# Front of the last stage's first chunk issued beside attention's last group

### Which function is being tuned?

```python
x = layernorm(x + attention(x))
q = (x @ Wq).reshape(b, t, 2, 4, 64)
sim = einsum('btphn,hkpn->pbthk', q, keys)              # 64 keys per half
sc, ix = top_k(sim, 8)
all_sc = sc[0][..., :, None] + sc[1][..., None, :]      # 8 x 8 sums
scores, pk = top_k(all_sc.reshape(b, t, 4, 64), 8)      # idx: the chosen of 512 experts
w = silu(einsum('btd,bthkd->bthk', x, down_embed[idx])) * softmax(scores)
experts = einsum('bthk,bthkd->btd', w, up_embed[idx])
mlp = silu(x @ Wg + bg) * (x @ Wu + bu) @ Wd + bd
out = layernorm(x + mlp + experts)
```

### What does the change do?

The front of chunk 0 (`weigh`, `sum`, variance, norm, `turn`, `sim`, top-8, candidates, thresholds, and the sums `S` of tiles 0 and 1) is issued inside attention's last two groups: GpSimd's and ScalarE's parts before the last group or in it, TensorE's at score steps 0, 5, 8, 10, 12 and 14 of the last group, VectorE's after its own work on attention. For it the loads of the softmax sums and of attention's output move into the two groups before the last, and the reciprocal moves among group 14's row maxima. The tiles that are now needed in both blocks share SBUF with `vaug`, `qs`, `Qx` and `Kx`. The last stage has lists of its own for the beginning and the end (in `hid0:0` the number behind the colon is the chunk), and the list of the middle rounds has some steps exchanged. In the diff, declarations, semaphores and the call sites of `rounds` are left out.

```diff
@@ -79,6 +80,7 @@
 X_SLOTS = 3
 VG_AT = 41
+RCP_AT = 24
...
-PE_ORDER = ("sim2+1 hid0+1 mix3-1 sum+2 out2-1 hid1+1 out3-1 sim3+1 hid2+1 exp0+1 exp1+1 mix0 turn+2 exp2+1 "
-             "mix1 exp3+1 out0 hid3+1 mix2 sim0+2 out1 sim1+2").split()
-ACT_ORDER = ("cs2+1 g0+1 g1+1 e4 sq-1 sp+2 cs3+1 e5 g2+1 d0+1 d1+1 e6 x0+1 xt+2 l0+1 e7 d2+1 d3+1 g3+1 e0+1 "
+PE_ORDER = ("sim2+1 hid0+1 mix3-1 sum+2 out2-1 hid1+1 out3-1 sim3+1 exp0+1 exp1+1 hid2+1 mix0 turn+2 mix1 "
+             "exp2+1 exp3+1 out0 hid3+1 mix2 sim0+2 out1 sim1+2").split()
+ACT_ORDER = ("cs2+1 g0+1 g1+1 e4 sq-1 sp+2 cs3+1 e5 d0+1 d1+1 g2+1 e6 x0+1 xt+2 l0+1 e7 d2+1 d3+1 g3+1 e0+1 "
              "x1+1 cs0+2 cs1+2 e1+1 l1+1 e2+1 e3+1").split()
-DVE_ORDER = ("h1+1 m4 j0 j1 top2+1 norm+2 m5 t0+1 w0 top3+1 h2+1 den0+1 fin-1 m6 j2 m7 w1 h3+1 t1+1 j3 m0+1 "
-             "den1+1 w2 top0+2 m1+1 m2+1 top1+2 w3 m3+1 h0+2").split()
+DVE_ORDER = ("h1+1 j0 m4 j1 top2+1 m5 t0+1 norm+2 w0 top3+1 h2+1 den0+1 fin-1 m6 j2 m7 w1 h3+1 t1+1 j3 m0+1 "
+             "top0+2 den1+1 w2 m1+1 m2+1 top1+2 w3 m3+1 h0+2").split()
 POOL_ORDER = ("low0 add2-1 s2 cand1 nb0 add3-1 low1 weigh+2 s3 nb1 s0+1 add0 add1 pow-1 cand0+1 rstd+2 s1+1").split()
-FIRST_ROUND, LAST_ROUND = -2, CHUNKS
+
+
+SUM_AT, TURN_AT, SIM_AT, S_AT = 0, 5, (8, 10, 12, 14), (8, 8)
+
+BEGIN = {
+    "PE": ("hid0:0 sum:1 hid1:0 hid2:0 exp0:0 exp1:0 turn:1 exp2:0 exp3:0 hid3:0 sim0:1 sim1:1 sum:2 sim2:1 "
+           "hid0:1 hid1:1 sim3:1 exp0:1 exp1:1 mix0:0 turn:2 hid2:1 exp2:1 mix1:0 exp3:1 out0:0 hid3:1 "
+           "mix2:0 sim0:2 out1:0 sim1:2").split(),
+    "ACT": ("g0:0 g1:0 sp:1 g2:0 d0:0 d1:0 x0:0 xt:1 l0:0 d2:0 d3:0 g3:0 e0:0 x1:0 cs0:1 cs1:1 e1:0 l1:0 e2:0 "
+           "cs2:1 e3:0 g0:1 g1:1 e4:0 sp:2 cs3:1 e5:0 d0:1 d1:1 g2:1 e6:0 x0:1 xt:2 l0:1 e7:0 d2:1 d3:1 g3:1 "
+           "e0:1 x1:1 cs0:2 cs1:2 e1:1 e2:1 l1:1 e3:1").split(),
+    "DVE": ("h0:0 h1:0 norm:1 h2:0 den0:0 h3:0 m0:0 den1:0 top0:1 m1:0 m2:0 top1:1 m3:0 h0:1 h1:1 m4:0 j0:0 "
+           "j1:0 top2:1 norm:2 t0:1 top3:1 m5:0 w0:0 h2:1 den0:1 m6:0 j2:0 m7:0 w1:0 h3:1 t1:1 j3:0 m0:1 "
+           "den1:1 top0:2 w2:0 m1:1 m2:1 top1:2 w3:0 m3:1 h0:2").split(),
+    "POOL": ("weigh:1 s2:0 rstd:1 low0:0 low1:0 weigh:2 nb0:0 s3:0 s0:1 add0:0 nb1:0 add1:0 cand0:1 rstd:2 "
+           "s1:1").split(),
+}
+END = {
+    "PE": ("sim2:7 hid0:7 mix3:5 out2:5 hid1:7 out3:5 exp0:7 sim3:7 hid2:7 exp1:7 mix0:6 exp2:7 mix1:6 "
+           "hid3:7 out0:6 exp3:7 mix2:6 out1:6 mix3:6 out2:6 out3:6 mix0:7 mix1:7 out0:7 mix2:7 out1:7 "
+           "mix3:7 out2:7 out3:7").split(),
+    "ACT": ("cs2:7 g0:7 g1:7 e4:6 sq:5 d0:7 e5:6 cs3:7 g2:7 d1:7 e6:6 x0:7 e7:6 l0:7 d2:7 g3:7 d3:7 e0:7 x1:7 "
+           "e1:7 l1:7 e2:7 e3:7 e4:7 e5:7 sq:6 e6:7 e7:7 sq:7").split(),
+    "DVE": ("m4:6 h1:7 j0:6 j1:6 top2:7 m5:6 t0:7 top3:7 h2:7 w0:6 den0:7 fin:5 m6:6 j2:6 m7:6 w1:6 h3:7 t1:7 "
+           "j3:6 m0:7 w2:6 den1:7 m1:7 m2:7 w3:6 m3:7 m4:7 j0:7 j1:7 m5:7 w0:7 m6:7 j2:7 fin:6 m7:7 w1:7 "
+           "j3:7 w2:7 w3:7 fin:7").split(),
+    "POOL": ("low0:6 add2:5 s2:6 cand1:6 nb0:6 add3:5 low1:6 s3:6 nb1:6 s0:7 add0:6 add1:6 pow:5 cand0:7 s1:7 "
+           "s2:7 low0:7 add2:6 cand1:7 nb0:7 add3:6 low1:7 s3:7 nb1:7 add0:7 add1:7 pow:6 add2:7 add3:7 "
+           "pow:7").split(),
+}
+FULL_ROUNDS = range(1, CHUNKS - 2)
...
-def rounds(order):
-
-    for c in range(FIRST_ROUND, LAST_ROUND + 1):
+    at = next((i for i, ch in enumerate(rest) if ch in "+-:"), len(rest))
+    return name, int(rest[:at]) if at else None, int(rest[at:].strip(":")) if at < len(rest) else 0
+
+
+def rounds(engine, order):
+
+    for word in BEGIN[engine]:
+        name, part, c = step_of(word)
+        yield name, c, part
+    for c in FULL_ROUNDS:
         for word in order:
             name, part, ahead = step_of(word)
-            if 0 <= c + ahead < CHUNKS:
-                yield name, c + ahead, part
+            yield name, c + ahead, part
+    for word in END[engine]:
+        name, part, c = step_of(word)
+        yield name, c, part
...
+
+
+        QK = sb("QK", [P, 2 * GH * SEQ])
+        Qx, Kx = [QK[:, GH * SEQ * w:GH * SEQ * (w + 1)].bitcast(BF16).rearrange("p (u h t) -> p u h t", u=2, h=GH)
+                  for w in range(2)]
+        S, = pieces(QK, (TPC, RH, NEXP))
+
+        front = sb("front", [P, QS * PARTS * CHUNK])
+        qs = front[:].bitcast(BF16).rearrange("p (n w s t) -> p n w s t", n=QS, w=2, s=PARTS)
...
@@ -649,21 +710,32 @@
                         for u in range(2):
                             group(2 * i + u, u, True)
                     group(GROUPS - 4, 0, True)
-                    group(GROUPS - 3, 1, False)
-                    group(GROUPS - 2, 0, False)
-
+
+                    n = GROUPS - 3
+                    sp.wait_ge(s_ready, SPG * n + ONE)
+                    load_parts(sp, Qa[:, 0], Ka[:, 0], bass.ds(n + 1, 1), sop_loaded[0])
                     for half in range(2):
                         sp.wait_ge(o_stored[half], 16 * HG * (BATCH - 1) + ONE)
-                    for b in range(BATCH - 1):
+                    for b in range(BATCH - 2):
                         load_dens(sp, b)
-                    store_o(GROUPS - 1, 0)
-
+                    store_o(n, 0)
+                    m_rows(n + 1, 0, bass.ds(n + 1, 1))
+                    load_dens(sp, BATCH - 2)
+                    store_o(n, 1)
+
+                    n = GROUPS - 2
                     sp.wait_ge(rcp_made, 1)
                     sp.dma_start(r_scr[0:BATCH - 1].rearrange("b p t -> p b t"),
                                  dn[:, 0:BATCH - 1, :]).then_inc(rcp_stored, 16)
+                    sp.wait_ge(s_ready, SPG * n + ONE)
+                    load_parts(sp, Qa[:, 1], Ka[:, 1], bass.ds(n + 1, 1), sop_loaded[1])
                     sp.wait_ge(rcp_stored, 16)
                     for c in range(2):
                         load_att(sp, c)
+                    store_o(n, 0)
+                    m_rows(n + 1, 1, bass.ds(n + 1, 1))
+                    store_o(n, 1)
+                    store_o(GROUPS - 1, 0)
                     store_o(GROUPS - 1, 1)
                 @block.gpsimd
...
@@ -677,17 +749,35 @@
                     pool.memset(Qa[:], 0.0).then_inc(pads_made, 1)
                     pool.memset(Ka[:], 1.0).then_inc(pads_made, 1)
-                    def group(n):
+                    def early_sums(t):
+                        pool.wait_ge(sim0_copied, t + 1)
+                        for g in range(2):
+                            heads = sim[:, t, :].rearrange("p (w h k) -> p w h k", w=2, h=RH)[:, :, 2 * g:2 * g + 2, :]
+                            pool.tensor_tensor(S[:, t, 2 * g:2 * g + 2, :].rearrange("p h (x y) -> p h x y", x=XIN),
+                                               heads[:, 0, :, 0:XIN].unsqueeze(3).broadcast_to([P, 2, XIN, NK]),
+                                               heads[:, 1].unsqueeze(2).broadcast_to([P, 2, XIN, NK]),
+                                               ALU.add).then_inc(s_made, 1)
+
+                    def group(n, last=False):
                         for r, k in enumerate(DIAG_UNITS):
                             step = UNITS[k][1][1][3]
                             for hh in range(GH):
+                                for t in range(len(S_AT)):
+                                    if last and S_AT[t] == GH * r + hh:
+                                        early_sums(t)
                                 wait_alone(pool, exp_done, SPG * n + GH * k + hh + 1 + FREE, pads_made)
                                 diag = probs[:, k % 2, hh, 0:2 * step].rearrange("p (a c) -> p a c", a=2)[:, :, 0:P]
                                 pool.affine_select(out=diag, in_=diag, compare_op=ALU.is_ge, fill=0.0, base=0,
                                                    pattern=[[0, 2], [1, P]], channel_multiplier=-1).then_inc(masked, 1)
-                    with pool.Fori(0, GROUPS) as n:
+                    with pool.Fori(0, GROUPS - 1) as n:
                         group(n)
+                    pool.wait_ge(att_loaded[0], 32)
+                    pool.wait_ge(v_staged, 2 + GROUPS)
+                    pool.tensor_tensor(attnT[:, 0, :], attO[:, 0, :], rcpB[:, 0, :], ALU.mult).then_inc(attnT_ready, 1)
+                    pool.wait_ge(var_ready, 1)
+                    pool.tensor_tensor(rstd[:, 0, 0, :], veps[:, 0, 0, :], mhalf[:], ALU.pow).then_inc(rstd_ready, 1)
+                    group(GROUPS - 1, True)
...
-                            if e == COPY_AT[1] and not isinstance(n, int):
+                            if e == COPY_AT[1] and (not isinstance(n, int) or n > 0):
                                 copy_out(n - 1, 1)
...
@@ -717,8 +807,19 @@
                                            ACT.Exp, scale=SM_SCALE).then_inc(exp_done, 1)
                     group(0)
-                    with act.Fori(1, GROUPS) as n:
+                    with act.Fori(1, GROUPS - 1) as n:
                         group(n)
```

(135 more changed lines are left out.)

### What does the profiler show before the change?

One profiled execution on the slowest core, in us unless ns is written; L12 is line 12 of the kernel. 1 busy time (PEld: TensorE's weight loads), 2 busy tenths in 40 slices (PEclk: granted clock), 3 DMA queues, 4 the chain that ended last, 5 costly groups with the idle time before them and its releaser, 6 DMA issues. The chain is left out here.

```text
span 828.8 us, 17377 instructions
## 1 busy us (share of the span) xinstructions
PE 724.1 (87%) x4345; PEld 329.7 (40%) x4345; DVE 668.9 (81%) x2273; ACT 567.9 (69%) x926; POOL 410.3 (50%) x500
## 2 busy tenths in 40 slices
PE   5758999999999999999999998688779789798675
PEld 3422233332333333333333332243557456465465
DVE  5979999898998998989989991147877888778794
ACT  4720377666775776667666768659798987998872
POOL 7881122131123112211222133259999998999982
PEclk9985799999999999999999999989999997998997
DMA  6984536444643563355336321201001101000000
GB/s 180 281 211 108 116 73 143 107 89 93 141 99 74 114 140 72 93 123 124 87 74 142 85 64 39 95 17 37 1 2 39 39 1 39 16 24 14 1 13 26
DMA packets 58954, 67.05 MB, mean 81 GB/s; under 512 B 15488, under 2 KB 33536, under 8 KB 58880
## 3 DMA queue, kind: packets, MB, share of 16 engines
q1 hardware_dynamic: 53120, 62.35, 31.4%
q10 hardware_dynamic: 5184, 2.36, 1.0%
q0 software_dynamic: 576, 1.57, 0.7%
HBM read 46.73 MB, written 19.53 MB: 80 GB/s over the span
## 5 line engine op out<-in xcount | busy, mean ns | idle before, releaser
L715 ACT ACTIVATE probs<-ps 128x384 f32<-128x384 f32 (+2 forms) x384 | 291.2, 809 | 174.1 <-PE ps L769 171.9
L686 POOL TENSOR_SCALAR_AFFINE_SELECT probs<-probs 128x256 f32<-128x256 f32 x256 | 102.8, 406 | 362.0 <-ACT probs L715 359.5
L737 PE MATMUL ps<-Kx,Qx 128*128 128x512 bf16 (+3 forms) x768 | 230.8, 346 | 22.3 <-DVE mx L829 11.6
L825 DVE CUSTOM_DVE_ANT_0 junk<-ps,tri 128x256 bf16<-128x256 f32 (+3 forms) x512 | 228.6, 487 | 20.4 <-PE ps L737 17.1
L769 PE MATMUL ps<-Qa,Ka 128*128 128x512 bf16 (+3 forms) x768 | 179.4, 328 | 3.2 <-ACT probs L715 2.9
L829 DVE TENSOR_REDUCE mx<-ps 128x1 f32<-128x512 f32 x256 | 162.0, 680 | 17.4 <-issue 11.5
L755 PE MATMUL ps<-probs,Vg 128*9 128x512 f32 (+3 forms) x1536 | 153.4, 488 | 0.3 <-POOL probs L686 0.3
L737 PEld LDWEIGHTS ps<-Kx,Qx 128*128 128x128 bf16 x768 | 69.4, 97 | 211.5 <-DVE mx L825 84.8
L977 POOL TENSOR_TENSOR S<-sim 128x1024 f32<-128x1024 f32 x64 | 122.9, 1939 | 4.8 <-ACT sim L1076 4.8
L1259 DVE SCALAR_TENSOR_TENSOR A<-S,T,ps 128x511 f32<-128x511 f32 x128 | 89.9, 739 | 2.3 <-ACT ps L1087 1.6
L1087 ACT ACTIVATE ps<-S,nb 128x512 f32<-128x512 f32 x128 | 83.1, 682 | 12.5 <-DVE A L1259 11.9
(11 more groups left out here) (116 smaller groups left out, 827.6 us busy)
## 6 DMA issues: line engine op xcount, KB each, us to landing
Qx<-q_scr SPq DMA_DIRECT2D x48, 192.0 KB
Kx<-k_scr SPq DMA_DIRECT2D x48, 192.0 KB
Qa<-q_scr SPq DMA_DIRECT2D x48, 192.0 KB
Ka<-k_scr SPq DMA_DIRECT2D x48, 192.0 KB
o_scr<-Os SPq DMA_DIRECT2D x32, 256.0 KB, 2.1
q_scr<-qs SPq DMA_DIRECT2D x34, 128.0 KB, 3.4
k_scr<-qs SPq DMA_DIRECT2D x18, 128.0 KB, 3.7
xin<-in_L_attn_x_dram ACTq DMA_DIRECT2D x8, 256.0 KB, 4.4
```

The source lines that it names most:

```text
L686: pool.affine_select(out=diag, in_=diag, compare_op=ALU.is_ge, fill=0.0, base=0, pattern=[[0, 2], [1, P]], channel_multiplier=-1).then_inc ...
L715: act.activation(probs[:, k % 2, hh, 0:width], ps[:, bank:bank + 2, :].rearrange("p a c -> p (a c)")[:, 0:width], ACT.Exp, scale=SM_SCALE) ...
L737: pe.matmul(ps[:, X_BANK + f % X_SLOTS, 0:c1 - c0], Qx[:, u, hh, P * i:P * (i + 1)], Kx[:, u, hh, c0:c1], start=True, stop=True).then_inc( ...
L825: dve.tensor_tensor_reduce(out=junk[:, f % 4, 0:w], in0=src, in1=tri[:, CHUNK - w:CHUNK], scale=1.0, scalar=-BIG, op0=ALU.add, op1=ALU.max ...
```

### How fast was the old version?

| what | before |
|---|---|
| median of 3 runs (lowest to highest) | 830.46 us (830.42 to 831.88) |
| the profiled execution | 830.56 us, span 828.8 us |
| TensorE busy | 724.1 us, 87% of the span |
| VectorE busy | 668.9 us, 81% |
| ScalarE busy | 567.9 us, 69% |
| GpSimd busy | 410.3 us, 50% |
| exponentials of attention (line 715, ScalarE, 384) | 291.2 us |
| key sums `S` (line 977, GpSimd, 64) | 122.9 us |
| exponentials of the last stage (line 1087, ScalarE, 128) | 83.1 us |

### What happened to the run time?

Run time went down by 1.1%.

The changed kernel takes 821.81 us (median of 4 runs, 820.33 to 823.41) against 830.44 us; the ratio is 0.9891, 95% interval [0.9872, 0.9910]: faster by 8.6 us. The profiled execution took 822.99 us with a span of 821.3 us.

What follows compares the result with a forecast made beforehand. The prediction took the latency of chunk 0's front to bound the kernel between attention and the last stage. About 16 us removed, less 7 to 8 us given back, leaves 8, plus 0.5 us from exchanged steps: 822 us, range 816 to 828.

Steps and rivals of the forecast that it cites:

- 16 us gained in the gap between attention and the last stage: Between attention's last products and the last stage's first exponential: moving chunk 0's front steps out removes about 16 of 32.8 us.
- 7 to 8 us given back inside attention: In attention's last two groups: reciprocal, later loads and added TensorE work together cost 7 to 8 us, leaving 8 gained.
- 0.5 us gained by the exchanged steps: In the last stage's middle rounds and end: the exchanged steps count as 0.5 us.
- one steady round of 33.7 us: In the last stage: work repeats about every 33.7 us per chunk, so the gap's loss should come off the end.
- 17 us had been forecast to stay: Before the first exponential: one key sum, chunk 1's weighing, softmax, activations with table loads and a load wait keep 17 us.
- the reload of the maxima at about 508.5 us: In the queue before the last group: Qa loads move from 501 to about 508.5 us, landing after the first scores' 508.52.
- the group's start 4 to 6 us late: In attention's last group: exponentials start 4 to 6 us late, from later Qa loads and ScalarE waiting for the projection.
- some 4 us of added TensorE work: In attention's last group, which has few gaps: transposes and similarities add some 4 us of TensorE work.
- 1.5 us for the reciprocal: In group 14's maxima: the moved reciprocal, 2.55 us long, holds TensorE's ring for about 1.5 us.
- The side named as the way to a slower kernel: Last group waits another 8 us for attention loads, middle rounds each lose 0.5 us: 833 us; chance of slower 0.07.

### Why the total was right and two of its terms were wrong

The time was forecast at 822 us, 816 to 828, and is 821.81 us. The forecast added 16 us gained in the gap between attention and the last stage, 7 to 8 us given back inside attention, and 0.5 us gained by the exchanged steps. The first term held; the other two were far off, in opposite directions, so that the total came out by luck.

- **The main cause of the measured gain is the middle lists, through TensorE's clock.** The forecast booked all exchanged steps, of the middle and of the end, at 0.5 us. Put alone on the kernel before, the new lists for the middle rounds gave 826.07 us (ratio 0.9918, interval 0.9902 to 0.9935); with them put back to the old ones in the changed kernel, 829.31 us remained (0.9964). Before, three of five rounds took 33.6 to 35.6 us and two took 32.4 us with the same list. In the long ones the granted clock fell to 1.2 GHz; in the longest, an expert product took 2.05 us in place of 1.02, and GpSimd, otherwise nearly full, waited 2.44 us. The four profiled kernels with the old middle lists and nothing in TensorE's gaps have 20 such rounds: the clock falls in all 12 of 33.6 us or more and in none of the 8 of 32.4 us.

  The old list leaves TensorE standing twice for about 2 us between products, with 2 us of work between; the new list puts other steps there and leaves one wait of about 1.8 us and others of 1.03 us or less. That it is the clock, and not the shorter waits themselves, was shown by filling: with the old lists and three thrown-away matmuls per chunk (from the second chunk on) in the two gaps the kernel took 824.56 us (0.9902), at a granted clock of 1.00 and 32.4 us in every round.

  The step that failed was reading the kernel as one steady round of 33.7 us, with nothing in it to gain: that was a mean of rounds of 32.4 us and rounds with a lowered clock. What makes the clock fall in one round and not in the next of the same list stays open: in one of the three long rounds it fell behind both waits, in the other two right behind the first, and in the two short rounds the same two waits, of 2.00 to 2.11 us, left it at 1.00. The Trainium skill, "TensorE: Matmul & The Clock Gate", Part 1, states that TensorE's default is the throttled rate and that activity releases it. The traces agree, by the clock of 1.00 once the gaps are filled.

- **The front taken out of the gap: 16 us forecast, 14.6 us measured.** Attention's end to the last stage's first exponential fell from 32.8 to 18.2 us, of which 17 us had been forecast to stay. With the old middle lists the gap was 18.5 us, with the early loads alone 33.2 us: it is the early steps, with the beginning's own lists, that close it, not the middle lists or the loads. Another 2.9 us, which the forecast did not name, came off between the first exponential and the first chunk's second norm (46.7 to 43.9 us; 43.9 us too with the old middle lists). The early steps and the beginning's lists were not run apart.

- **What attention gives back: 7 to 8 us forecast, 12.6 us measured.** The forecast saw that the queue would take the attention loads ahead of the last group's maxima, put the reload of the maxima at about 508.5 us and the group's start 4 to 6 us late. The reload was issued at 514.19 us and the first scores came 9.0 us late: the store of the maxima waited behind the loads issued ahead of it, 8.9 us from its issue to the reload's, against 2.3 us before, with the DMA engines 97% busy from 505 to 513 us. The loads and the moved reciprocal alone, with no step of the front moved, ended attention 9.0 us later and took 840.73 us (1.0097); with the maxima put ahead of the attention loads in that kernel the delay was 2.7 us and the time 835.09 us (1.0029).

  In the whole change 9.0 of the 12.6 us stand ahead of the last group's first scores; the other 3.6 arise inside the group, which took 26.5 us from its first scores to its last products, against 22.8 us before. The forecast had some 4 us of added TensorE work there, and this was not run apart. Profiles of kernels with the same attention differ by up to 2.1 us in its end (530.8 to 532.9 us for the three without these loads), so the small terms are not sharp. The parts that the forecast lists (1.5 us for the reciprocal, 4 to 6 us of late start, some 4 us of work) make 9.5 to 11.5 us if they do not overlap, more than the 7 to 8 us it put down, and it names no overlap. The Trainium skill, "DMA: Bandwidth & Descriptors", section "Queues, rings and completion order", states that a transfer's semaphore write lands only after every earlier write from the same DMA engine. The traces fit it, with 2.3 us from store to reload with little ahead of it and 8.9 us behind the loads, but they do not separate it from the time that the busy engines need for the loads themselves.

- **The end's own lists: counted into the 0.5 us gained, a loss measured.** From the second norm of chunk 5 to the end the span went from 50.0 to 53.6 us. Taking only the end's lists out gave 819.68 us, and 49.8 us for that stretch. The loss shows in the stretch; its size in whole runs is not settled, and what in the lists costs it was not looked into.

- **The side named as the way to a slower kernel** was a last group that waits 8 us more and middle rounds that each lose 0.5 us. The first half happened in part (5 us more than forecast); the rounds went the other way, by 1.25 us each on average (33.6 to 32.3 us). Without the new lists the change would have been worth 0.36%, interval 0.18% to 0.54%.

So the total came out right because gains that were not forecast, about 6 us in the rounds and 3 us at the start of the last stage, met losses that were not forecast, about 5 us in attention, 4 us at the end and 1 us in the gap.

### What carries over to other kernels?

Before a repeated stage is booked as constant, time each round and set the granted clock beside it: here rounds of two lengths from one list were a clock that fell in some of them, and another step, or a thrown-away matmul, in TensorE's gaps was worth more than the front that was moved. A small store that something waits for belongs ahead of bulk loads in the queue: here its place took 6.3 us off attention's end. And where a forecast has several terms, check each in the trace: a right total can hold two wrong ones.

### What was not expected of the hardware?

TensorE's clock fell to half although no wait of TensorE in the middle rounds was longer than 2.11 us, and it did so in only some rounds of the same list (from about 621, 682.5 and 751 us, not in the two rounds between, which have the same waits). Three added matmuls per chunk, whose results are never read, shortened the kernel by about 1%.
